# One order of work for a layer pipeline: z tiles first, token norms and squares moved, router in five parts, weight columns stored apart

### What is the reference?

```python
h = tok(A, B, x, log_dt, 512)                      # 64 rows per sequence
h = concatenate([h, softmax(table)[x_txt]], axis=1)    # 192 rows of 512
# attn: W_in gives z (1024), x B C (1152), dt (16)
xBC = silu(conv4(xBC)); dt = softplus(dt + dt_bias)
state = state * exp(dt * A) + dt * B * x; y = state @ C + D * x
y = y * silu(z)
y = y * rsqrt(mean(y * y) + eps) * norm_w
h = h + y @ W_out.T
# ffn on layernorm(h): 32 experts, top 8; the lower 4 choices move to a
# similar expert of the upper 4 where the similarity is >= 0.5
h = h + sum_e combine[:, e] * ((silu(x @ g_e) * (x @ u_e)) @ down_e)
```

### What was edited?

In the layer: the order of projections becomes all z tiles, then all x tiles. The tokens of pair i+2 are normed and transposed in pass i, amid the outputs, and no longer at the start of the next pass. The squares' column sums come behind output 0 instead of in front of it. The router is spread over two passes and gets a ring bank of its own for the places; its 32 weight columns are stored apart from the 512 rows, so the pipeline runs one pass longer. ScalarE takes over from VectorE the bias and absolute value of the step, the copy of the step columns, and the normed rows for the router (as scale and bias); the square activation stands behind the fourth x tile. A copy of the similarities is left out and PSUM is read in place. In the experts: the transposes of the hidden move from the end of a tile's work to the start of the next one's, which leaves their place among the products as it was, while the register loads of tile numbers are gathered ahead of them. The prologue transposes a zeroed hidden.

```diff
-XZ_ORDER = [("x", k) for k in range(4)] + [(c, k + (4 if c == "x" else 0)) for k in range(4) for c in "zx"] + \
-    [("z", k) for k in range(4, MI)]
+XZ_ORDER = [("z", k) for k in range(MI)] + [("x", k) for k in range(MI)]
...
             def _(pe):
...
                     if pairs(n):
-                        pe.wait_ge(xn_done, n + 1)
-                        if n:
-                            pe.wait_ge(td_done, n)
-                        for t in range(KD):
-                            last = tr(ps_tr[:, t], hin[:, t * P:(t + 1) * P], ident[:])
-                        last.then_inc(tr_done, 1)
                         pe.wait_ge(xnt_done, n + 1)
...
-                    if pairs(i):
-                        square_columns(i)
-                        output(i, 0)
+                    if pairs(r):
+                        one_hots(r)
                     if pairs(n):
                         gram(n)
                     if pairs(i):
+                        output(i, 0)
+                    if pairs(r):
+                        similarities(r)
+                    if pairs(i):
+                        square_columns(i)
                         output(i, 1)
-                    if pairs(r):
-                        places(r)
+                    if pairs(n + 1):
+                        token_rows(n + 1)
                     if pairs(i):
                         output(i, 2)
```

VectorE's order of a pass becomes:

```diff
-                for i in range(-1, PAIRS + 1):
-                    n, r = i + 1, i - 1
+                for i in range(-1, PAIRS + 2):
+                    n, r, w = i + 1, i - 1, i - 2
...
+                    if pairs(w):
+                        router_columns(w)
...
+                    if pairs(w):
+                        router_counts(w)
...
                     if pairs(r):
                         router_logits(r)
+                    if pairs(w):
+                        router_places(w)
+                    if pairs(n + 1):
+                        new_tokens(n + 1)
                     if pairs(r):
                         router_choices(r)
+                    if pairs(n + 1):
+                        norm_tokens(n + 1)
                     if pairs(n):
-                        step_columns(n)
                         for c in range(2, N_CONV):
                             conv(n, c)
+                            if c == 7:
+                                gram(n)
                     if pairs(r):
                         router_weights(r)
```

The experts, on TensorE:

```diff
                 with pe.Fori(0, iters_r) as i:
                     for n in range(2):
                         arrivals = entry(pe, F_W, i * 2 + n + 1, 16 * W_DMAS * E)
                         r = entry(pe, F_RING, i * 2 + n + 1, W_RING - 1)
+                        r_down = entry(pe, F_RING, i * 2 + n, W_RING - 1)
+                        hidden(1 - n, i * 2 + n + 1)
                         pe.wait_ge(w_in, arrivals)
...
-                        down(i * 2 + n, i * 2 + n + 1)
-                        pe.wait_ge(h_dve, i * 2 + n + 1)
-                        for q in range(2):
-                            last = tr(ps_ht[0:FH, q], hh[n][:, q * FH:(q + 1) * FH], ident[:])
-                        last.then_inc(ht_pe, 1)
+                        down(r_down, i * 2 + n + 1)
```

More of the change, by code:

```diff
@@ L705, in ring_order @@
             order += [("bc", n, 0), ("bc", n, 1)]
-        if i >= 0:
-            order += [("y", i, k) for k in range(N_Y)]
+        if 0 <= i < PAIRS:
+            order += [("y", i, k) for k in range(N_Y // 2)]
+        if i >= 2:
+            order.append(("pl", i - 2, 0))
+        if 0 <= i < PAIRS:
+            order += [("y", i, k) for k in range(N_Y // 2, N_Y)]
         if n < PAIRS:
             order += [(c, n, k) for c, k in XZ_ORDER]
-        if i >= 0:
+        if 0 <= i < PAIRS:
             order += [("o", i, j) for j in range(N_BLK)]
@@ L875, in load_residual, with store @@
                     sp.dma_start(hres[i % 2][:, 0].rearrange("p (i j) -> p i j", j=VCOLS), token_rows(a, i)).then_inc(res_in[i % 2], 16)
-                def store(rows, sem, dst, i):
+                def store(rows, sem, dst, c0, c1, i):
                     for j in range(N_BLK):
@@ L880, in store @@
                             r0 = i * (2 * SEQ) + b * SEQ + j * BLK
-                            sp.dma_start(a[dst][r0:r0 + BLK, :], rows[b * BLK:(b + 1) * BLK, j]).then_inc(sem, 16)
+                            sp.dma_start(a[dst][r0:r0 + BLK, c0:c1], rows[b * BLK:(b + 1) * BLK, j]).then_inc(sem, 16)
                 load_residual(0)
-                for i in range(-1, PAIRS + 1):
-                    n, r = i + 1, i - 1
+                for i in range(-1, PAIRS + 2):
+                    n, r, w = i + 1, i - 1, i - 2
+                    if pairs(n + 1):
+                        sp.wait_ge(tr_done, n + 1)
+                        load_tokens(n + 1)
+                    if pairs(r):
+                        sp.wait_ge(x2_done, r * 3 + 3)
+                        store(x2, x2_out, "xg", 0, D, r)
+                    if pairs(w):
+                        sp.wait_ge(mk_done, w + 1)
+                        store(xw, w_out, "xg", D, XW, w)
                     if pairs(n):
-                        if pairs(n + 1):
-                            sp.wait_ge(tr_done, n + 1)
-                            load_tokens(n + 1)
                         sp.wait_ge(td_in_done, n + 1)
@@ L967, in _ @@
                 text_rows(0)
-                for i in range(-1, PAIRS + 1):
-                    n, r = i + 1, i - 1
-                    late = pairs(i - 2)
+                for i in range(-1, PAIRS + 2):
+                    n, w = i + 1, i - 2
+                    if pairs(w - 1):
+                        fill_lists(20, 24)
                     if pairs(i):
@@ L1027, in tails, with step_columns, rows_in, routed_rows @@
                     nc.scalar.copy(xtail[:, m], xa[:, m, :, S0:SEQ]).then_inc(tail_done, 1)
+                def step_columns(i):
+                    act.wait_ge(td_tr, i + 1)
+                    nc.scalar.copy(td[:].rearrange("p k c -> p (k c)"), ps_tr[:].rearrange("p k t -> p (k t)")[:, 0:144]).then_inc(td_done, 1)
+                def rows_in(i):
+                    act.wait_ge(tr_done, i + 1)
+                    nc.scalar.copy(xnt[:], ps_tr[:]).then_inc(xnt_done, 1)
+                def routed_rows(k):
+                    act.wait_ge(nmr_done, k + 1)
+                    if k:
+                        act.wait_ge(x2_out, k * 96)
+                    for j in range(3):
+                        nc.scalar.activation(x2[:, j, 0:D], hres[k % 2][:, j], ACT.Identity, bias=nmr[:, j:j + 1],
+                                             scale=rstd[:, j:j + 1]).then_inc(x2_done, 1)
                 def decays(i, b):
@@ L1052, in _ @@
                         nc.scalar.activation(lg[:], lg[:], ACT.Exp).then_inc(lge_done, 1)
-                    for u, (kind, k) in enumerate(XZ_ORDER):
-                        if pairs(n):
[L1055 to L1069, removed]
+                    if pairs(n):
+                        for k in range(MI):
+                            if k == 0 and pairs(i):
+                                act.wait_ge(y_done, i * 2 + 2)
+                            nc.scalar.activation(zs[:, k], halves("z", n, k), ACT.Silu).then_inc(z_done, 1)
+                        x_silu(n, 0)
+                        x_silu(n, 1)
+                        step_columns(n)
+                    for k in range(MI):
+                        if pairs(n):
+                            if k == 0 and pairs(i):
+                                act.wait_ge(skip_done, i * N_Y + N_Y)
+                            first_tap(n, "x", k, k)
+                        if k == 3 and pairs(i):
                             act.wait_ge(y_done, i * 2 + 2)
@@ L1130, in state_products, with token_rows @@
                     last.then_inc(ring_pe, 1)
+                def token_rows(i):
+                    pe.wait_ge(xn_done, i + 1)
+                    if i:
+                        pe.wait_ge(td_done, i)
+                    for t in range(KD):
+                        last = tr(ps_tr[:, t], hin[:, t * P:(t + 1) * P], ident[:])
+                    last.then_inc(tr_done, 1)
                 def routed_rows(k, j):
@@ L1155, in one_hots @@
                     pe.wait_ge(oh_done, k + 1)
+                    if k:
+                        pe.wait_ge(sims_done, k)
                     for j in range(3):
@@ L1225, in _ @@
                         pe.wait_ge(xdt_done, i * N_XT + N_XT)
+                        for m2 in range(4):
+                            state_products(i, 0, m2)
+                    if pairs(w):
+                        places(w)
+                    if pairs(i):
+                        pe.wait_ge(m_done, i * 2 + 2)
                     for m2 in range(4):
                         if pairs(i):
-                            state_products(i, 0, m2)
+                            state_products(i, 1, m2)
```

(92 more changed lines are left out.)

133 lines of the change are left out of this document (68 added, 65 removed).

### Where does the old version spend its time?

The page is one execution under the profiler, slowest core; times in us unless marked ns, Lnnn a source line. Parts: engine busy times, 40 slices in busy tenths (PEclk is TensorE's granted clock), DMA queues, the critical chain, the costliest instruction groups (busy, mean ns, idle before and its releaser), DMA issues. The chain is left out here.

```text
span 2016.6 us, 29775 instructions
## 1 busy us (share of the span) xinstructions
PE 1632.1 (81%) x8741; PEld 1122.7 (56%) x8742; DVE 977.5 (48%) x2238; ACT 696.4 (35%) x1456; POOL 770.4 (38%) x635
## 2 busy tenths in 40 slices
PE   7999999965978878787878630588888888888896
PEld 7999999753655646465565320344444444444443
DVE  5464545244468777877877451133333333333332
ACT  2533434225726455462635000122222222222221
POOL 5211100000312474565547654243444444444443
PEclk9999999876889889888988565799999999999999
DMA  7010000041432232343331020566665666666644
GB/s 277 27 53 12 1 12 1 17 168 51 134 99 89 85 93 80 95 150 93 91 85 43 2 48 0 151 136 153 143 134 132 134 155 140 136 139 152 162 87 85
DMA packets 92310, 193.81 MB, mean 96 GB/s; under 512 B 34472, under 2 KB 42960, under 8 KB 87489
## 3 DMA queue, kind: packets, MB, share of 16 engines
q0 software_dynamic: 36464, 86.90, 19.7%
q1 hardware_dynamic: 55760, 105.78, 17.4%
HBM read 143.31 MB, written 49.32 MB: 96 GB/s over the span
## 5 line engine op out<-in xcount | busy, mean ns | idle before, releaser
L1810 PE MATMUL moe_ps_gu<-moe_wgu,moe_xt 128*128 x944 | 336.7, 500 | 60.4 <-issue 42.8
L1702 POOL DMA_INDIRECT out_h<-moe_yy,moe_idx_s x119 | 188.2, 1582 | 381.3 <-DVE moe_yy L1775 208.8
L1810 PEld LDWEIGHTS moe_ps_gu<-moe_wgu,moe_xt 128*128 128x128 f32 x944 | 171.0, 191 | 180.3 <-issue 87.2
L961 POOL DMA_INDIRECT scratch_slots<-lay_toki,lay_slot x192 | 219.7, 1144 | 60.8 <-issue 55.0
L1800 PE MATMUL moe_ps_y<-moe_wd,moe_ht 96*128 x476 | 229.0, 603 | 14.6 <-issue 12.5
L1738 ACT ACTIVATE moe_sl<-moe_ps_gu 128x192 f32<-128x192 f32 x118 | 39.1, 331 | 500.0 <-PE moe_ps_gu L1810 500.0
L1109 PE MATMUL lay_ring<-lay_xnt,win_sb 128*128 128x128 f32 (+2 forms) x1152 | 179.1, 306 | 28.5 <-DVE lay_xa L1315 23.1
L1182 PE MATMUL lay_ring<-head_wout,lay_yb 128*128 128x512 f32 x384 | 187.1, 645 | 0.0
L1109 PEld LDWEIGHTS lay_ring<-lay_xnt,win_sb 128*128 128x128 f32 (+2 forms) x1152 | 160.5, 209 | 37.8 <-DVE lay_xa L1315 25.1
L1770 DVE SCALAR_TENSOR_TENSOR moe_hh<-moe_sl,moe_cwv,moe_ps_gu 128x192 f32<-128x192 f32 x118 | 48.9, 414 | 221.2 <-ACT moe_sl L1738 221.2
L1315 DVE SCALAR_TENSOR_TENSOR lay_xa<-lay_ring,head_cw,lay_xa 128x378 f32<-128x378 f32 (+5 forms) x240 | 141.7, 609 | 25.9 <-ACT lay_xa L1013 20.2
(11 more groups left out here) (287 smaller groups left out, 2699.5 us busy)
## 6 DMA issues: line engine op xcount, KB each, us to landing
lay_m<-scratch_cum SPq DMA_DIRECT2D x16, 1536.0 KB, 7.4
moe_wgu<-in_wgu SPq DMA_DIRECT2D x32, 768.0 KB, 5.1
moe_wd<-in_wd SPq DMA_DIRECT2D x32, 384.0 KB, 6.8
scratch_xg<-lay_x SPq DMA_DIRECT2D x48, 136.0 KB
out_h<-lay_hres SPq DMA_DIRECT2D x48, 128.0 KB, 2.4
win_sb<-in_win SPq DMA_DIRECT2D x1, 4384.0 KB, 16.1
tok_u_raw<-in_tok_u SPq DMA_DIRECT2D x16, 256.0 KB, 4.2
tok_v_raw<-in_tok_v SPq DMA_DIRECT2D x16, 256.0 KB, 4.7
```

Source lines behind the costliest of these rows:

```text
L961: pool.indirect_dma_start(out=a["slots"], out_offset=bass.IndirectOffsetOnAxis(ap=slot[:, j, k:k + 1], axis=0), in_=toki[:, j:j + 1], in_o ...
L1702: pool.indirect_dma_start(out=a["out"], out_offset=bass.IndirectOffsetOnAxis(ap=idx_s[n][:, 0:1], axis=0), in_=yy[n][:], in_offset=None, b ...
L1810: last = mm(ps_gu[n][:], xt[n][:, t], wgu[:, bass.ds(r * KD + t, 1)].rearrange("p o n -> p (o n)"), start=t == 0, stop=t == KD - 1)
```

### How long did it take before?

| what | value |
|---|---|
| median of 3 runs | 2026.16 us (2018.8 to 2029.17) |
| the profiled execution | 2018.31 us, its span 2016.6 us |
| PE, DVE, ACT, POOL busy in the span | 81%, 48%, 35%, 38% |
| layer, 600 to 1050 us: PE busy | 360.2 of 450 us, granted clock 0.88 to 0.90 |
| layer, 600 to 1050 us: DVE busy | 349.6 of 450 us |
| layer, 600 to 1050 us: ACT, POOL busy | 229.3, 231.9 of 450 us |
| 1120 to 2016 us (end of layer, experts): PE busy | 679.1 of 896 us |
| expert tiles (instructions of the gate's silu) | 118 |

### What was expected?

TensorE was taken to set the pace in both stages, with VectorE close behind in the layer. From 2026 us, minus 49 (layer passes), plus 6 (additional pass), minus 25 (experts) gave 1958 us, range 1900 to 2010 us.

### What happened to the run time?

Change in run time: -2.6%.

The kernel after the change takes 1970.41 us (median of 4 runs, 1967.49 to 1972.26), the kernel before, run beside it, 2022.95 us. The ratio is 0.9742 with a 95% interval of 0.9718 to 0.9767: 2.6% faster, 52.5 us. The profiled execution has a span of 1965.8 us against 2016.6 us, so the two traces hold 50.8 us of it.

A forecast was written before the change was run, and what follows sets the result against it.

The forecast's parts named there:

- 49 us gained in the layer's passes: Layer: waits on TensorE worth 11 us a pass at most, counted as 7 us over seven full passes.
- 6 us given back at the layer's end: Layer's end: the additional pass puts the last pair's router, its places and lists, behind more serial work, 6 us back.
- 25 us gained in the experts: Experts: register loads moved behind the down product shrink gaps of 38 us; 25 us counted, as faster tiles meet the gather sooner.
- the cause named first for it: Layer: norming and transposing tokens amid the outputs should end TensorE's 7.5 us wait at the head of each pass.
- 38 us of gaps: Experts: all gaps like the 0.92 us one before the gate product, which better covered register loads should shrink.
- 7 us in each of seven passes: Layer: the part counted of at most 11 us a pass, since the five fixed orders meet in new places.
- the squares' sum: Layer: TensorE's third wait, 3.5 us a pass, should end with the square sums behind output 0.
- The first wait: Head of each layer pass: TensorE's 7.5 us wait for the normed tokens, which should vanish.
- The convolution's wait: Layer: TensorE's 4.6 us a pass until the convolution frees a ring bank, left standing despite z first.
- the convolutions, crowded into the x half: Layer: with z first ScalarE frees early banks, but the same convolutions crowd the x half, so the 4.6 us wait stays.

The follow-up runs named there:

- the kernel with the places behind them: Changed kernel with GpSimd's power ahead of the ten list entries, and the router's places moved on TensorE behind the state products: 1910.21 us, ratio to before 0.9454.

### Why was the prediction right, and where it was not?

The forecast was 1958 us, in the range 1900 to 2010 us, from a sum of 49 us gained in the layer's passes, 6 us given back at the layer's end and 25 us gained in the experts. Measured were 1970.41 us, 52.5 us faster instead of 68. The forecast of the experts held, in its size and in the edit that it named. That the layer came out near its number is in part luck, as the cause named first for it, taken alone, makes the kernel slower.

**The experts.** The forecast was that register loads hide better behind the down product (1.88 us) than behind the hidden's transposes (0.38 us), worth 25 us, with a part lost to the gather. This held: the experts went from 735.7 to 712.5 us, and with this edit alone the kernel gained 18 us (ratio 0.9907, 715.0 us for the experts). The forecast counted 38 us of gaps, those ahead of the gate product that the profile calls "issue" (42.8 us over the whole of the experts). There were more: 15.4 us ahead of the same product that the profile puts down to a weight load, and 12.5 us ahead of the down product, went too. Nor did the gaps vanish: 70.7 us of them became 39.4 us ahead of the hidden's transposes. TensorE's waits for the gather grew from 16.5 to 33.0 us.

**The layer's passes.** The forecast had 7 us in each of seven passes, out of 7.5 us for the normed tokens no longer waited for at the head of a pass and 3.5 us for the squares' sum. The total came out near (the last of the state products' long matmuls starts at 1082.5 us instead of 1125.1 us, 42.6 us earlier), and both waits all but went, but the step failed in three ways.

- The first wait was not worth its length. With this part alone (the next pair's tokens normed and transposed early) the kernel became slower by 0.65%, 2028.7 against 2015.7 us: the wait of 7.5 us at the head of the pass moved in among the state products as one of 4.9 us, and TensorE then ran 24 us at half its clock instead of some 5. A wait taken off one place was priced as its own length, without asking who would be late next, nor what would run behind the new gap.
- The convolution's wait, which the forecast left standing, is what z first took away. (It is 3.9 us a pass; the forecast's 4.6 us divides 23.1 us by five passes, where the stretch holds six such waits.) z first alone gives 20 us (ratio 0.9901), and the whole change without it is 0.5% slower than the kernel before, 62 us slower than the changed kernel. That run put back a few operations of ScalarE and VectorE with the order, so the 62 us are not of the order alone. The forecast feared that the convolutions, crowded into the x half, would keep the banks. They did not: in the changed kernel TensorE is busy for 40.7 of the 42.0 us that hold the second half of the z projections, all the x projections and the outputs.
- The gain was not even. The passes fell from 89 to 67 us while there was nothing to place or list, and came to 81 and then 90 us once there was. The new order puts ten list entries on GpSimd ahead of a small power (the variance to -1/2, for the norm ahead of the router) that VectorE, and behind it TensorE, must have. That wait is 9 us a pass and 47.6 us in all, and it leaves the clock at 0.50 for some 34 us of a pass. With the power put ahead of the entries the changed kernel came to 1929.2 us, a ratio to before of 0.9571 instead of 0.9742. The wait stands in no row of the kernel before; it is in the order of GpSimd's work, of which the forecast does not speak.

**The layer's end.** Forecast were 6 us for the additional pass. From the last state products to the first expert product it is 155.8 us before (1125.1 to 1280.9) and 170.8 us after (1082.5 to 1253.3), so 15 us are given back. GpSimd is busy with the 24 entries of the seventh pair up to 1177.5 us, and only then takes those of the eighth, whose counts VectorE had copied at 1163.5 us. The 20 us lost ahead of that fit the same wait: in the last two passes the kernel before has no more norms to wait for, while the changed kernel still waits 9.0 and 11.7 us ahead of its state products and runs them at the lower clock. This last part was read from the traces and not tested by itself. The term was too small by 9 us; the direction was right.

**The main cause of the measured outcome**, stated outright: of the 52.5 us, the experts' edit gives 18 to 23 us, z first 20 us by itself, since ScalarE and not VectorE then frees the banks of the first projections, and the rest of the layer's reordering about 14 us on top of the two. No run splits this last part. It takes the waits for the norms and the squares away, which gives passes of 67 us ahead of the places and lists (73 us even without z first), and it puts in the wait behind GpSimd's list entries (9 us in each pass of 90 us), which takes much of that back: exchanging this one pair of statements brings 34 us more. Without z first the rest of the reordering does harm: the kernel takes 0.5% more than before although the experts' edit is in it.

The Trainium skill, on the page "TensorE: Matmul & The Clock Gate", section "HAM oscillation — how this bites in real kernels", tells of a matmul kernel that waits for data in every turn of its loop and so starts every turn at the lower clock. The trace agrees for the layer: in the kernel after, each pass with a wait of 4.2 or 9.0 us shows a stretch at 0.50 behind it, and the pass of 67.0 us, which has no such wait, runs at 1.00.

### What carries over to other kernels?

In a pipeline of engines with fixed orders, removing the largest wait can move it to the next engine that is late. Before counting it, follow every engine's order, the least busy one's too, and look for a tiny result that many wait for behind a row of slow but patient work. Price a wait of TensorE by its length and by what runs behind it: here waits of 4.9 and 9.0 us ahead of small state products were followed by 24 and some 34 us at half clock, and one of 7.5 us ahead of projections by some 5 us. And when a change has several parts, compare pass by pass and not only in total: three passes of 67 to 81 us and three of 90 told here what a mean of 81 would have hidden.

### What did the runs show of the hardware?

**A granted clock that does not rise under work without a gap.** In the changed kernel TensorE was busy for 18.00 of 18.00 us (797.6 to 815.6 us) in state products and router products, and the granted clock was 0.50 throughout. It rose only after the z projections had begun at 814.3 us. In the kernel with the early norms alone it was the same, 24.00 of 24.00 us at 0.50, until the x projections came at 775.9 us. Entered at 1.00, the same state products ran on at 1.00 (four matmuls in 0.55 us instead of 0.91 us, in the kernel with the places behind them, and in the pass of 67.0 us of the kernel after). They did not always hold it: in the kernel before, at 498 us, the clock fell amid them behind waits of 1.16 and 0.35 us, and it stayed at 0.50 until the projections that begin at 508.9 us. What in the work makes the difference no run separates.

**VectorE held by GpSimd.** Here a small operation of VectorE took about as long as the GpSimd operation beside it. Kernel after:

```profile
707.92 3.72 POOL L949 TENSOR_TENSOR lay_yb<-lay_yb,lay_zs 128x1536 f32<-128x1536 f32 x1 [1.04 <-DVE lay_yb L1359]
708.39 3.47 DVE L1333 TENSOR_SCALAR lay_dtr<-lay_td_in,head_ea 16x384 f32<-16x384 f32 x1
```

Both end within 0.3 us of each other, and none of the eight such operations of the kernel before (L1297) takes over 0.41 us. There another one pays, the product for the softmax: 3.30 us for 128x96 elements beside the gating, 0.26 us in the kernel after. The Trainium skill's page "SBUF — State Buffer", section "🔬 SBUF: two separate sides", states that VectorE and GpSimd share one pair of ports by an exclusive lock, held for a whole instruction; the rows agree with it. The reordering moved the collision from one operation to another: about 3 us a pass went at the softmax product and about 3 us came at the other.
